# Linear attention ahead of the branch, with mask, weights and context loaded in another order

## What was changed

A second text, FIRST_ORDER, holds the stages of the linear attention up to x1 of batch 0, with the key mask's reduction (least), the count and the flag among them; every engine runs it once, ahead of the branch. The context and keys stages follow behind it. The mask is loaded after the weights and rows, and the context ahead of the flag. VectorE, not GpSimd, makes the low parts of the first two weight pieces; ScalarE writes only the f32 form of xnT, and VectorE copies the high part from it.

```diff
-WARM_UP = (42, 20, 30)
+WARM_UP = (42, 26)
...
+FIRST_ORDER = """
+enter 1, kv 0, round 3, q 0, count, turn xnT 1, round 4, sum 0, least, linear 0, round 5, kv 1,
+turn aoT 0, round 6, flag, q 1, round 7, sum 1, attended 0"""
 FEW_KEYS_ORDER = """
-enter 1, kv 0, round 3, q 0, turn xnT 1, round 4, sum 0, context 0 0, linear 0, round 5, kv 1,
-turn aoT 0, round 6, q 1, round 7, keys 0 0, sum 1, attended 0, linear 1, kturn 0 0, turn x1T 0, keys 0 1, query 0, qstack 0, turn aoT 1, kturn 0 1, context 1 0, qturn 0 0, qturn 0 1, qturn 0 2,
+context 0 0, keys 0 0, kturn 0 0, turn x1T 0, linear 1, keys 0 1, query 0, qstack 0, turn aoT 1, kturn 0 1,
+context 1 0, qturn 0 0, qturn 0 1, qturn 0 2,
...
-    MALL = share[:, 0:S2 * MROWS // 4].bitcast(U8).rearrange("p (r k) -> p r k", k=S2)
-    MLAST = m["mterm"][:, 0:1024].bitcast(BF16).rearrange("p (r k) -> p r k", r=MROWS)
+    MALL = m["mterm"][:, 0:S2 * MROWS // 4].bitcast(U8).rearrange("p (r k) -> p r k", k=S2)
+    MLAST = m["tmp"][:, 0:2, :].rearrange("p a b -> p (a b)").bitcast(BF16).rearrange("p (r k) -> p r k", r=MROWS)
...
-            sp.dma_start(MALL, io["mask"].rearrange("b o (p r) k -> (b o p) r k", r=MROWS)
-                         ).then_inc(s["mask_loaded"], 16)
+            for n in range(2):
+                load_raw(n)
...
-            for n in range(2):
-                load_raw(n)
+            load_raw(2)
             for t in range(NT, B * NT):
                 sp.dma_start(m["xr"][:, t, :],
                              io["x"][1, (t - NT) * P:(t - NT + 1) * P, :]).then_inc(s["x_loaded"][t], 16)
-            for n in range(2, NRAW):
+            sp.dma_start(MALL, io["mask"].rearrange("b o (p r) k -> (b o p) r k", r=MROWS)
+                         ).then_inc(s["mask_loaded"], 16)
+            for b in range(B):
+
+                sp.dma_start(m["cx"][:, b, :, :], io["ctx"][b, SKIPPED:S2, :].rearrange("(k p) d -> p k d", p=P)
+                             ).then_inc(s["cx_loaded"][b], 16)
+            for n in range(3, NRAW):
                 load_raw(n)
...
-            pool.wait_ge(s["mask_loaded"], 16)
-            pool.tensor_copy(MLAST, MALL[:, :, SKIPPED:S2]).then_inc(s["mask_cast"], 1)
-
+
+            pool.wait_ge(s["xt_split"], NC)
             for n, name in enumerate(pieces):
+                if n < 2:
+                    continue
+                if n == 3:
+                    pool.wait_ge(s["mask_loaded"], 16)
+                    pool.tensor_copy(MLAST, MALL[:, :, SKIPPED:S2]).then_inc(s["mask_cast"], 1)
...
                     if name == "xnT":
-                        for part in "Hf":
-                            ins = act.activation(xt(part, b, c), pt, ACT.Identity, bias=m["bet"][:, c:c + 1],
-                                                 scale=m["gam"][:, c:c + 1])
-                        ins.then_inc(s["act_emptied"], 1)
+                        act.activation(xt("f", b, c), pt, ACT.Identity, bias=m["bet"][:, c:c + 1],
+                                       scale=m["gam"][:, c:c + 1]).then_inc(s["act_emptied"], 1)
                         continue
...
                         emptied(dve, name, b, c)
+                        chain(dve.tensor_copy(xt("H", b, c), xt("f", b, c)))
                         dve.tensor_tensor(xt("L", b, c), xt("f", b, c), xt("H", b, c).bitcast(F32),
                                           ALU.subtract).then_inc(s["xt_split"], 1)
...
             enter(0)
 
-            dve.wait_ge(s["mask_loaded"], 16)
-            dve.tensor_reduce(m["least"][:, 0:1], MALL[:, :, 0:SKIPPED].bitcast(U16), AX.XY, ALU.min)
+            for n in range(2):
+
+                dve.wait_ge(s["w_high"], n + 1)
+                src = m["raw"][:, raw_slot(n)[0], :].rearrange("p (c n) -> p c n", c=2)
+                dve.tensor_tensor(piece("L", pieces[n]), src, piece("H", pieces[n]).bitcast(F32),
+                                  ALU.subtract).then_inc(s["w_split"], 1)
+            dve.memset(V1[:, :, :, P:P + 1], 1.0).then_inc(s["ks_ready"], 1)
             split_rows("xnT", 0)
...
+            def key_mask():
+
+                dve.wait_ge(s["mask_loaded"], 16)
+                dve.tensor_reduce(m["least"][:, 0:1], MALL[:, :, 0:SKIPPED].bitcast(U16), AX.XY, ALU.min)
...
+            def take_flag():
...
+            for stage, *at in FIRST:
+                if stage == "kv":
+                    linear_kv(*at)
+                elif stage == "least":
+                    key_mask()
+                elif stage == "flag":
+                    take_flag()
...
             keep_warm(WARM_UP[0])
             transposed("xnT", 0)
             keep_warm(WARM_UP[1])
-            pe.wait_ge(s["mask_cast"], 1)
...
-            keep_warm(WARM_UP[2])
+            for stage, *at in FIRST:
+                if stage == "kv":
+                    linear_kv(*at)
+                elif stage == "count":
+                    pe.wait_ge(s["mask_cast"], 1)
...
+                elif stage == "flag":
+                    pe.wait_ge(s["mask_least"], 1)
+                    pe.transpose(banks[7][0:1, 0:P], m["least"][:, 0:1],
+                                 m["ident"][:, :]).then_inc(s["least_turned"], 1)
...
-                for stage, *at in schedule(kts):
+                for stage, *at in schedule(kts)[len(FIRST):]:
```

More of the change, by code:

```diff
@@ L120, in passes, with stages @@
     return [2 * q, 2 * q + 1] if len(kts) == 2 else [q]
+def stages(text):
+    out = []
+    for step in text.split(","):
+        stage, *at = step.split()
+        out.append((stage, *(int(a) if a.isdigit() else a for a in at)))
+    return out
+FIRST = stages(FIRST_ORDER)
 def expert_stages():
@@ L156, in schedule @@
     if len(kts) > 2:
[L157 to L160, removed]
+        plan = FIRST + [
+            ("linear", 1), ("turn", "aoT", 1), ("attended", 1), ("turn", "x1T", 0), ("turn", "x1T", 1)]
         for j in range(2 * B):
@@ L172, in schedule @@
         return plan + experts
-    plan = []
-    for step in FEW_KEYS_ORDER.split(","):
-        stage, *at = step.split()
+    plan = FIRST[:]
+    for stage, *at in stages(FEW_KEYS_ORDER):
         if stage == "experts":
-            plan, experts = plan + experts[:int(at[0])], experts[int(at[0]):]
+            plan, experts = plan + experts[:at[0]], experts[at[0]:]
         else:
-            plan.append((stage, *(int(a) if a.isdigit() else a for a in at)))
+            plan.append((stage, *at))
     return plan + experts
@@ L554, in load_ctx @@
                 q, g = n // KG, n % KG
-                if n >= 2:
+                if n < 2:
+                    sp.wait_ge(s["cx_loaded"][n], 16)
+                else:
                     filled(sp, "cT", (n - 2) // KG, (n - 2) % KG)
@@ L572, in rest @@
             def rest():
-                if K == 2:
-                    for n in range(B):
-                        load_ctx(n)
                 for b in range(B):
@@ L805, in _ @@
             round_piece(2)
+            for stage, *at in FIRST:
+                if stage == "kv":
+                    linear_kv(*at)
+                elif stage == "q":
+                    linear_q(*at)
+                elif stage == "turn":
+                    evacuate(*at)
+                elif stage == "round":
+                    round_piece(*at)
             def rest():
@@ L885, in route @@
                                    bank("route", b)[:, 0:NT * E_], ACT.Exp, scale=-1.0).then_inc(s["act_emptied"], 1)
-                for stage, *at in schedule(kts):
[L888 to L892, removed]
+                for stage, *at in schedule(kts)[len(FIRST):]:
+                    if stage == "turn":
                         evacuate(*at)
-                    elif stage == "round":
-                        round_piece(*at)
                     elif stage == "mask":
@@ L1026, in _ @@
             enter(0)
-            dve.wait_ge(s["mask_loaded"], 16)
-            dve.tensor_reduce(m["least"][:, 0:1], MALL[:, :, 0:SKIPPED].bitcast(U16), AX.XY, ALU.min)
-            split_rows("xnT", 0)
[L1033 to L1045, removed]
@@ L1046, in _ @@
-            dve.tensor_scalar(m["flag"][0:1, 0:1], m["least"][0:1, 0:1], 257.0, None,
-                              ALU.is_equal).then_inc(s["flag_ready"], 1)
-            dve.memset(V1[:, :, :, P:P + 1], 1.0).then_inc(s["ks_ready"], 1)
-            dve.wait_ge(s["consts"], 5)
+            for n in range(2):
[3 more added lines that the diff above has]
+                                  ALU.subtract).then_inc(s["w_split"], 1)
@@ new lines, in _ @@
+            dve.memset(V1[:, :, :, P:P + 1], 1.0).then_inc(s["ks_ready"], 1)
+            split_rows("xnT", 0)
+            dve.wait_ge(s["consts"], 5)
+            def key_mask():
+                dve.wait_ge(s["mask_loaded"], 16)
+                dve.tensor_reduce(m["least"][:, 0:1], MALL[:, :, 0:SKIPPED].bitcast(U16), AX.XY, ALU.min)
+                dve.wait_ge(s["mask_counted"], 1)
+                counts = banks[7][:, 0:2 * B]
```

(59 more changed lines are left out.)

## The program it belongs to

```python
xn = _layer_norm(x, gamma, beta)                    # linear attention
q, k, v = split(xn @ Wqkv)                          # 16 heads of 16
q = elu(q) + 1; k = elu(k) + 1
kv = einsum('bhld,bhle->bhde', k, v)
out = einsum('bhld,bhde->bhle', q, kv) / (einsum('bhld,bhd->bhl', q, k.sum(axis=2)) + 1e-6)
x1 = _layernorm(x + (x + out @ Wout))
attn = softmax(where(mask, -inf, (x1 @ Wq + bq)(ctx @ Wk + bk)^T * 0.25))   # cross attention
x2 = _layernorm(x1 + (attn @ (ctx @ Wv + bv)) @ Wp + bp)
out = _layernorm(x2 + experts(x2))                  # top 2 of 8, relu squared
```

## Where the time went without the edit

| what | before |
|---|---|
| median of 3 runs | 349.18 us (348.56 to 349.59) |
| the profiled execution: own time, span | 350.86 us, 349.0 us |
| busy: PE, PEld, DVE, ACT, POOL | 299.7, 242.3, 244.1, 152.2, 86.0 us |
| mean granted TensorE clock | 0.91 |
| chain that ended last, by engine | PE 63%, DVE 21%, ACT 6% |
| mean of a 128x512 TENSOR_TENSOR on VectorE (L1200, L1205) | 734 ns, 728 ns |
| mask load | one DMA of 1024 KB |

### Profiler output for the unedited kernel

One profiled execution on the slowest core, in us unless ns is written; L12 is line 12 of the kernel. 1 busy time (PEld: TensorE's weight loads), 2 busy tenths in 40 slices (PEclk: granted clock), 3 DMA queues, 4 the chain that ended last, 5 costly groups with the idle time before them and its releaser, 6 DMA issues.

```text
span 349.0 us, 5442 instructions
## 1 busy us (share of the span) xinstructions
PE 299.7 (86%) x1909; PEld 242.3 (69%) x1909; DVE 244.1 (70%) x622; ACT 152.2 (44%) x281; POOL 86.0 (25%) x114
## 2 busy tenths in 40 slices
PE   5496995989799798897799969979999999999950
PEld 5485895878557444555357959778888889999950
DVE  6865569689958466678165985976796674666696
ACT  1537461330765555672674324424444444444410
POOL 3602150692405851200000000225555520000000
PEclk9989898756989989799699998989999999999995
DMA  7914210032000040200000000011211000000002
GB/s 212 243 59 91 62 56 5 1 93 60 2 0 2 0 122 0 60 3 1 2 0 0 2 1 2 0 48 54 60 54 60 3 2 0 2 0 2 1 33 96
DMA packets 18931, 13.02 MB, mean 37 GB/s; under 512 B 3920, under 2 KB 18768, under 8 KB 18768
## 3 DMA queue, kind: packets, MB, share of 16 engines
q1 hardware_dynamic: 18896, 12.60, 12.9%
HBM read 11.54 MB, written 1.05 MB: 36 GB/s over the span
## 4 chain that ended last, share of the span: by engine, by line
PE 63%; DVE 21%; ACT 6%; issue 3%; DMA 3%; SPq 2%; POOL 1%; ACTq 0%; DVEq 0%
PE bank L1291 25%; PE bank L1558 18%; DVE mx L1125 5%; PE bank L1498 5%; PE bank L1455 3%; PE bank L1473 2%; PE bank L1399 2%; PE bank L1308 2%; ACT pr L851 2%; DMA raw<-in_L_attn_Wqkv 2%; DVE xr L955 2%; DVE st L937 2%; PE bank L1508 2%; DVE qt L1205 1%; PE bank L1527 1%
## 5 line engine op out<-in xcount | busy, mean ns | idle before, releaser
L871 ACT ACTIVATE xtf<-bank 128x512 f32<-128x512 f32 x48 | 28.7, 599 | 81.3 <-PE bank L1291 79.7
L1200 DVE TENSOR_TENSOR mterm<-xtf 128x512 f32<-128x512 f32 x48 | 35.2, 734 | 36.9 <-ACT xtf L871 36.8
L1125 DVE TENSOR_REDUCE mx<-bank 128x2 f32<-128x512 f32 x64 | 39.8, 684 | 17.2 <-PE bank L1455 17.2
L1558 PE MATMUL bank<-weH,qt 128*128 128x256 f32 x192 | 40.3, 292 | 4.3 <-DVE qt L1205 4.1
L1558 PEld LDWEIGHTS bank<-weH,qt 128*128 128x128 f32 x192 | 32.3, 196 | 8.1 <-DVE qt L1205 6.8
L1205 DVE TENSOR_TENSOR qt<-mterm,qt 128x512 fp32r<-128x512 f32 x48 | 34.9, 728 | 1.7
L647 POOL CAST weH<-raw 128x512 fp32r<-128x512 f32 x12 | 8.8, 735 | 99.6 <-PE bank L1558 99.6
L879 ACT ACTIVATE qt<-xtf 128x512 fp32r<-128x512 f32 x48 | 30.3, 632 | 1.5
L1218 DVE SCALAR_TENSOR_TENSOR xr<-bank,comb,xr 128x256 f32<-128x256 f32 x64 | 26.4, 474 | 2.7 <-PE bank L1558 2.7
L1558 PE MATMUL bank<-weL,qt 128*128 128x256 f32 x96 | 27.6, 288 | 0.0
L1291 PE MATMUL bank<-xtH,weH 128*128 128x512 f32 x48 | 19.5, 406 | 0.0
(11 more groups left out here) (225 smaller groups left out, 739.9 us busy)
## 6 DMA issues: line engine op xcount, KB each, us to landing
raw<-in_L_ffn_w SPq DMA_DIRECT2D x48, 128.0 KB, 2.2
xr<-in_x SPq DMA_DIRECT2D x8, 128.0 KB, 3.9
share<-in_mask_Bx1xSxS_bk SPq DMA_DIRECT2D x1, 1024.0 KB, 6.9
out<-xr SPq DMA_DIRECT2D x8, 128.0 KB, 2.0
raw<-in_L_attn_Wqkv SPq DMA_DIRECT2D x3, 256.0 KB, 6.4
cx<-in_ctx SPq DMA_DIRECT2D x2, 256.0 KB, 3.0
raw<-in_L_xattn_Wk SPq DMA_DIRECT2D x2, 128.0 KB, 4.5
raw<-in_L_xattn_Wv SPq DMA_DIRECT2D x2, 128.0 KB, 4.9
```

The costliest lines, as they stand in the source:

```text
L871: act.activation(HID[:, n % 2, :], bank("h", n)[:, :], ACT.Relu).then_inc(s["act_emptied"], 1)
L1125: dve.tensor_reduce(m["mx"][:, i, first:first + 3:2, 0], bank("smax", j, i, n)[:, :].rearrange("p (h k) -> p h k", h=2), AX.X, ALU.max).th ...
L1200: chain(dve.tensor_tensor(HLOW[:, n % 2, :], HID[:, n % 2, :], HID[:, n % 2, :], ALU.mult))
L1558: ins = pe.matmul(y, {"H": HHI, "L": HLO}[x_][:, n % 2, i * P:(i + 1) * P], expert_weights(y_, u)[:, D:2 * D], start=(k == 0 and p == 0 an ...
```

## Timing with the edit

Run time went up by 1.4%.

| what | after |
|---|---|
| median of 4 runs | 355.45 us (353.42 to 357.35) |
| the kernel before, run beside it | 349.38 us (348.56 to 351.99, 4 runs) |
| ratio after to before, 95% interval | 1.0139 (1.0095 to 1.0184): slower by 1.4% |
| the profiled execution: own time, span | 354.98 us, 353.2 us |
| mean granted TensorE clock of the four runs | 0.894, 0.883, 0.878, 0.874, in the order of their times from short to long |

From the page of the kernel after: span, busy time by engine, and the granted clock in 40 slices of 8.8 us.

A forecast was written before the change was run, and what follows sets the result against it. The prediction took the change to act on the first 70 of 349 us: x1 some 8 us earlier, most lost to a series of 7 us and the second linear output, about 1 left, so 348.2 us, from 344.8 to 351.0.

The forecast's parts named there:

- First matmul of the linear attention near 13.5 us: Front of the kernel: with six 128x512 VectorE passes at 0.73 us each ahead, it starts 6 us early, against 19.62.
- x1 of batch 0 near 50 us: End of the first linear attention stages: x1 of batch 0 complete near 50 us, against 58.36 before.
- Seven microseconds in series before x1's transposes: Behind x1: branch, context's low part, key matmuls, bias, stacking and key transposes run in series, 7 us, transposes near 57.5.
- Taking the branch: First part of the series behind x1: about 1 us to take the branch.
- the six key matmuls: Part of the series behind x1: 1.4 us at full clock, near 2.6 at half.
- The second linear output ahead of the queries at 2 to 3 us: Behind x1's transposes: this output, free before, now stands ahead of the queries and costs 2 to 3 us.
- Of 8 us about 1 remains: At the queries: most of the 8 us gained at x1 is lost to the series; about 1 us remains.
- The later stages keep it: Stages from the queries on: they keep the remaining lead of about 1 us.
- The way to a slower kernel that the prediction named: Behind the branch: TensorE's clock falls while waiting, all steps at half speed, about 350.8 us; slower by over 0.3%: 0.30.

## Afterwards

### Why the prediction was wrong

The forecast was 348.2 us, 1 us less than before, in a range from 344.8 to 351.0; the changed kernel took 355.45 us, 1.4% more. The main cause of the outcome is TensorE's granted clock. In the changed kernel it stood at half for about 27 us between 115 and 145 us, against 5 us before, and the same instructions went from 1.2 us ahead of the kernel before to 4.05 us behind (the cross attention runs in four passes, in each of which VectorE takes the maxima of the scores: first maxima of pass 2 at 118.55 against 119.78 us, first of pass 3 at 144.97 against 140.92). With dummy matmuls in the waits of TensorE for query stacks and attention outputs, between 112 and 187 us in both kernels, these maxima stood 19.65 us apart in the changed kernel and 19.64 us in the kernel before, where they had stood 26.42 and 21.14 apart. The loss was gone, and the changed kernel took 344.6 us, the kernel before 347.0.

Point by point:

- First matmul of the linear attention near 13.5 us: it came at 12.97, against 19.62 before. Right. VectorE's copies took 0.43 us where 0.73 was assumed.
- x1 of batch 0 near 50 us: 51.24, against 58.36. Right within 1.3 us. The mask's reduction took 3.34 us on VectorE at 27.98, as it had before.
- Seven microseconds in series before x1's transposes, at 57.5: they started at 57.81. The sum was right, its parts less so. Taking the branch cost nothing on VectorE (the context's low part starts at 51.15, as the row of x1 ends), where 1 us had been put; the six key matmuls took 2.9 us (51.94 to 54.85), at half clock.
- The second linear output ahead of the queries at 2 to 3 us: 3.4 us (58.72 to 62.14).
- Of 8 us about 1 remains: the number came out, 1.45 us at the first maxima (72.03 against 73.48) and 1.64 us at 115 us, but by luck. By the prediction's own terms x1's transposes are 1.8 us earlier (57.5 against 59.34) and the second linear output costs 2 to 3 us behind them, so that 0.2 to 1.2 us is lost and none is left. In the traces 1.53 us less 3.42 would have left the queries 1.9 us late; they started level (63.63 against 63.69) because x1's transposes and the second keys took 2.40 us where the kernel before needed 4.35, at a granted clock of 0.50 (59.34 to 63.69). Of the 1.4 us between there and the first maxima about 1.1 are the clock again and 0.3 a VectorE cast (0.79 against 1.10 us). The lead is also smaller than the spread: with the same program ahead of them, the first maxima came at 70.63 to 74.12 us in four profiles of the changed kernel and at 73.48 and 74.72 us in two of the kernel before.
- "The later stages keep it": this step failed. They kept it for 45 us and then lost 5.7 us (from 1.64 ahead at 115 us to 4.05 behind at 145) in stages that the change does not touch. The prediction put nothing for the clock of the later stages, as if it were a property of the stage; the traces show that it is not, for the same eight matmuls took 1.07 us in the kernel before and 1.93 us in the changed one. With memsets and more warming matmuls that make x1 3.1 us later, the changed kernel was even 2.9 us shorter (352.6 us), while the kernel before, 4.4 us later at its first maxima with the same additions, ended 4.2 us later.
- The way to a slower kernel that the prediction named was a clock that falls while TensorE waits behind the branch. TensorE did wait there, 5.82 us, and did run the key matmuls at half clock, but that was inside the sum and did not make the front later than before. The clock decided, at another place.

What stays open is why the clock stays down for 27 us after the change and for 0 to 7 us of 117 to 145 us in the other profiles, with the same stages there. It is not idle time in sum: from 125 to 135 us TensorE is busy throughout at half clock. It is not the shape of the matmuls either: the kernel before runs the same ones at 1.00 from 130 to 140 us. Filling the waits for attention outputs alone gave 346.8 us and kept the clock at 1.00 through 140 us with TensorE's wait for GpSimd at 114 us still there; filling only that wait gave runs from 348.0 to 357.65 us. And four runs of the changed kernel show a range of mean clocks (0.874 to 0.894) that lies below nearly all runs of the kernel before (0.887 to 0.921 in 31 runs, of which the two at 0.887 took 355 us); only one of the four was traced, and they do not show that every execution of it loses the clock in the same place.

### What to carry to other kernels

Work that becomes shorter ahead of a chain of short TensorE bursts moves those bursts in time, and the granted clock behind it may come out otherwise; compare the clock by stretch in both traces before looking for the cost in the lines that changed. When two versions differ by a per cent, fill TensorE's waits in both and compare again: here that turned 1.4% slower into 0.7% faster in the medians (344.6 to 347.0, with intervals that overlap) and was worth more than the change itself. Compare an early mark over several profiles too, before a lead of 1 us is called a gain: here the same front varied by 3.5 us. Independent stages that filled the waits of a chain cost next to nothing where they stood: with context and keys moved behind it, x1 came 7.1 us earlier and its transposes only 1.5.

### What the runs showed of the hardware

TensorE at half clock while busy without a pause was not expected: the matmuls from 121.53 to 137 us in the changed kernel follow each other with no wait, and the rows read 0.50. Most of them use 49 or 64 rows or 32 columns of the array; the dummy matmuls, with which the clock read 0.94 to 1.00 over 117 to 145 us, are 128x128. That the size matters is not shown, and the kernel before ran the same shapes at 1.00 from 130 to 140 us. The Trainium skill (TensorE: Matmul & The Clock Gate, section "A second HAM failure mode: psum-queue depth-cycling") says that small idle times between groups of matmuls can make the clock swing between its two levels. The trace agrees in that the clock fell near 117 us with no wait but short ones about it (1.34 us at 114 us, 0.68 us at 119.8); it does not show why the clock stayed down from 121.53 to 137 us without any.

VectorE's low split of the second row tile of batch 1 took 1.63 us at 24.94 where the first took 0.69 at 23.88, while GpSimd ran its 1.38 us subtraction from 24.65. The Trainium skill (SBUF — State Buffer, section "Terms") says that VectorE and GpSimd hold a shared pair of ports for a whole instruction and the loser waits; the two rows agree with that.
